# A state-space block's front end interleaved with the states of the sequence ahead, its convolution folded into matmuls

### Which function is being tuned?

```python
def _mamba_fwd(hidden_states, in_proj_w, conv_w, conv_b, x_proj_w, dt_proj_w, dt_proj_b, A_log, D_skip, out_proj_w):
    B, L, _ = hidden_states.shape
    xz = hidden_states @ in_proj_w
    x, z = jnp.split(xz, 2, axis=-1)
    p = D_CONV - 1
    x_ncl = jnp.transpose(x, (0, 2, 1))
    x_conv = lax.conv_general_dilated(x_ncl, conv_w[:, None, :], window_strides=(1,), padding=[(2 * p, p)], feature_group_count=D_INNER, dimension_numbers=('NCH', 'OIH', 'NCH'))[:, :, :L]
    x_conv = x_conv + conv_b[None, :, None]
    x_conv = jax.nn.silu(x_conv)
    x_bld = jnp.transpose(x_conv, (0, 2, 1))
    x_dbl = x_bld @ x_proj_w
    dt_low = x_dbl[..., :DT_RANK]
    Bc = x_dbl[..., DT_RANK:DT_RANK + D_STATE]
    Cc = x_dbl[..., DT_RANK + D_STATE:]
    dt = dt_low @ dt_proj_w + dt_proj_b
    delta = jax.nn.softplus(dt + dt_proj_b)
    A = -jnp.exp(A_log)

    def step(h, inp):
        d, u, b, c = inp
        dA = jnp.exp(d[..., None] * A)
        h = h * dA + (d * u)[..., None] * b[:, None, :]
        y = jnp.einsum('bdn,bn->bd', h, c)
        return (h, y)
    ...
    y = jnp.transpose(ys, (1, 0, 2)) + x_bld * D_skip
    y = y * jax.nn.silu(z)
    return y @ out_proj_w
```

### Which lines change?

- The in-projection's x half and the convolution become four accumulating matmuls per channel tile, with weights multiplied by the tap (made once, on GpSimd) and the input read at four token offsets. VectorE's eight convolution instructions and the evacuation of x go.
- The split into bf16 parts takes two ScalarE copies and two VectorE subtractions on parts of the partitions, in place of seven VectorE instructions.
- The softplus polynomial has degree 8 and is written as four quadratic factors. ScalarE squares (e minus a root's real part), and VectorE adds a constant and multiplies: eight instructions over 512 columns, in place of ten over 1,024.
- The skip is a matmul with a diagonal matrix into the sum over states. The product of delta and u goes to GpSimd.
- The hardware loop is written out into 64 steps (4 sequences of 16 states). The front of sequence b+1 is placed among the states of sequence b, and the end of b-1 among the first states of b. Buffers that live across that are doubled, and the PSUM banks are dealt out anew.

The diff, cut to its core; of the functions printed above only the new lines and those that stay are shown, and the tile declarations are left out:

```diff
 NST, DIN, RANK, CONV = 16, 256, 8, 4
-XPW = RANK + 2 * NST
+BC = 2 * NST
 SHIFT = 2 * (CONV - 1)
-LOG1P = [float(c) for c in np.polynomial.chebyshev.Chebyshev.interpolate(
-    lambda e: np.log1p(e) / e, 9, domain=[0, 1]).convert(kind=np.polynomial.Polynomial).coef]
+LOG1P = np.polynomial.chebyshev.Chebyshev.interpolate(
+    lambda e: np.log1p(e) / e, 8, domain=[0, 1]).convert(kind=np.polynomial.Polynomial)
+LOG1P_LEAD = float(LOG1P.coef[-1])
+LOG1P_QUADS = [(-float(r.real), float(r.imag) ** 2) for r in LOG1P.roots() if r.imag > 0]
+QUADS = len(LOG1P_QUADS)
 def cnt(it, per_unit, j, k=0):
...
         xm = sb("x_main", [P, B, T])
-        xf = sb("x_ffn", [P, B, T + 1])
+        xpad = sb("x_ffn", [P, B, SHIFT + T])
+        xf = xpad[:, :, SHIFT - 1:]
         ident = sb("ident", [P, P])
...
+        MB_IN = (("win", "mb_in_w"), ("cols", "mb_cols"), ("xw", "mb_x_w"), ("dtw", "mb_dt_w"),
+                 ("alog", "mb_alog"), ("wout", "mb_out_w"), ("bc", "mb_bc_pick"))
+        mb_b, mb_c, mb_bu, mb_y = (psum[:, 0, :], psum[:, 1, :]), psum[:, 3, :], psum[:, 2, :], (psum[:, 4, :], psum[:, 5, :])
+        front = (psum[:, 6, :], psum[:, 7, :])
+        dt_ps = (front[1], front[0])
+        out_ps = front[1]
+        bu_ps = [(mb_bu, mb_b[0]), (mb_bu, mb_b[1])]
+        STEPS_M = B * NST
+        def mamba_in(eng):
+            eng.wait_ge(ms["in"], (len(MB_IN) + 1) * 16)
...
         def pe_mamba():
             T_ = nc.tensor
+            mamba_in(T_)
             T_.wait_ge(ln_done[2], B)
+            T_.wait_ge(ms["zero"], 1)
+            T_.wait_ge(ms["weights"], 3)
+            def conv(b, j, taps):
+                if 0 in taps and b > 0:
+                    T_.wait_ge(ms["delta"], 2 * b)
+                    if j == 1 and b > 1:
+                        T_.wait_ge(x_ready, 3 * B + b - 1)
+                for k in taps:
+                    last = T_.matmul(front[j], mb["wt"][:, k, P * j:P * j + P], xpad[:, b, k:k + T],
+                                     start=(k == 0), stop=(k == CONV - 1))
+                if CONV - 1 in taps:
+                    last.then_inc(ms["conv_mm"], 1)
+            def gate(b, j):
+                T_.wait_ge(ms["u_ev"], 2 * b + j + 1)
+                T_.matmul(front[j], mb["win"][:, DIN + P * j:DIN + P * j + P], xf[:, b, 1:1 + T], start=True, stop=True)\
+                    .then_inc(ms["z_mm"], 1)
+            def x_proj(b):
+                T_.wait_ge(ms["u_ev"], 2 * b + 2)
+                T_.wait_ge(ms["z_ev"], 2 * b + 1)
                 for j in range(2):
+                    last = T_.matmul(front[0], mb["xw"][:, j, :], mb["u"][:, j, :], start=(j == 0), stop=(j == 1))
                 last.then_inc(ms["xd_mm"], 1)
+            def dt_proj(b, j):
+                T_.wait_ge(ms["low"], b + 1)
+                if j == 0:
+                    T_.wait_ge(ms["z_ev"], 2 * b + 2)
+                else:
+                    T_.wait_ge(ms["rest"], b + 1)
+                T_.matmul(dt_ps[j], mb["dtw"][:, P * j:P * j + P], mb["xdt"][:, :], start=True, stop=True)\
+                    .then_inc(ms["dt_mm"], 1)
+            def spread(s):
+                b, n = divmod(s, NST)
+                if n == 0:
+                    T_.wait_ge(ms["lo"], b + 1)
+                if s >= 2:
+                    T_.wait_ge(ms["h"], 2 * s - 2)
+                T_.matmul(mb_b[s % 2], mb["bc"][:, n, :], mb["parts"][:, b % 2, :], start=True, stop=True)\
+                    .then_inc(ms["b_mm"], 1)
+                wait(T_, ms["c_ev"], s)
+                T_.matmul(mb_c, mb["bc"][:, NST + n, :], mb["parts"][:, b % 2, :], start=True, stop=True)\
+                    .then_inc(ms["c_mm"], 1)
+            def skip(b):
+                wait(T_, ms["yo"], 2 * b)
                 for j in range(2):
+                    last = T_.matmul(mb_y[j], mb["skip"][:, j, :], mb["u"][:, j, :], start=True, stop=False)
+                last.then_inc(ms["skip_mm"], 1)
+            def state_sum(s, j):
+                T_.wait_ge(ms["hc"], 2 * s + j + 1)
+                T_.matmul(mb_y[j], ident[:, :], mb["hc"][:, s % 2, j, :], start=False, stop=(s % NST == NST - 1))\
+                    .then_inc(ms["y_mm"], 1)
+            def out(b):
+                T_.wait_ge(ms["yo"], 2 * b + 2)
+                T_.wait_ge(ms["delta"], 2 * min(b + 2, B))
                 for j in range(2):
+                    last = T_.matmul(out_ps, mb["wout"][:, j, :], mb["yo"][:, j, :], start=(j == 0), stop=(j == 1))
                 last.then_inc(ms["out_mm"], 1)
+            conv(0, 0, range(CONV))
+            conv(0, 1, range(CONV))
+            gate(0, 0)
+            gate(0, 1)
+            x_proj(0)
+            dt_proj(0, 0)
+            dt_proj(0, 1)
+            spread(0)
+            for s in range(STEPS_M):
+                b, n = divmod(s, NST)
+                if n == 1:
+                    skip(b)
+                if s > 0:
+                    state_sum(s - 1, 0)
+                if s + 1 < STEPS_M:
+                    spread(s + 1)
+                if s > 0:
+                    state_sum(s - 1, 1)
+                if n == 1 and b > 0:
+                    out(b - 1)
+                if b + 1 < B:
+                    if n == 0:
+                        conv(b + 1, 0, (0, 1))
+                    if n == 2:
+                        conv(b + 1, 0, (2, 3))
+                    if n == 3:
+                        conv(b + 1, 1, (0, 1))
+                    if n == 4:
+                        conv(b + 1, 1, (2, 3))
+                    if n == 5:
+                        gate(b + 1, 0)
+                        gate(b + 1, 1)
+                    if n == 6:
+                        x_proj(b + 1)
+                    if n == 7:
+                        dt_proj(b + 1, 0)
+                        dt_proj(b + 1, 1)
+            state_sum(STEPS_M - 1, 0)
+            state_sum(STEPS_M - 1, 1)
+            out(B - 1)
         def act_mamba():
             A_ = nc.scalar
+            mamba_in(A_)
             A_.activation(mb["a"][:, :, :], mb["alog"][:, :, :], ACT.Exp).then_inc(ms["a1"], 1)
+            A_.wait_ge(ms["cols"], 2 + QUADS)
+            def silu(b):
+                A_.wait_ge(ms["conv_mm"], 2 * b + 2)
+                wait(A_, ms["skip_mm"], b)
+                wait(A_, ms["du"], 2 * b)
                 for j in range(2):
+                    A_.activation(mb["u"][:, j, :], front[j], ACT.Silu, bias=mb["cols"][:, j, 0:1]).then_inc(ms["u_ev"], 1)
+                wait(A_, ms["yo"], 2 * (b - 1))
+                for j in range(2):
+                    A_.wait_ge(ms["z_mm"], 2 * b + j + 1)
+                    A_.activation(mb["zs"][:, b % 2, j, :], front[j], ACT.Silu).then_inc(ms["z_ev"], 1)
+            def first_part(b):
                 A_.wait_ge(ms["xd_mm"], b + 1)
+                wait(A_, ms["dt_mm"], 2 * b)
+                A_.activation(mb["xdt"][:, :], front[0][0:RANK, :], ACT.Copy).then_inc(ms["low"], 1)
+                wait(A_, ms["c_mm"], NST * (b - 1))
+                A_.activation(mb["parts"][:, b % 2, :], front[0], ACT.Copy).then_inc(ms["hi"], 1)
+            def middle_part(b):
+                A_.wait_ge(ms["rest"], b + 1)
+                A_.activation(mb["parts"][64:P, b % 2, :], mb["rest"][64:P, :], ACT.Copy).then_inc(ms["mid"], 1)
+            def dt_exp(b, j):
+                A_.wait_ge(ms["dt_mm"], 2 * b + j + 1)
+                A_.activation(mb["rl"][:, j, :], dt_ps[j], ACT.Relu, bias=mb["b2"][:, j:j + 1]).then_inc(ms["relu"], 1)
+                A_.activation(mb["ab"][:, j, :], dt_ps[j], ACT.Abs, bias=mb["b2"][:, j:j + 1]).then_inc(ms["abs"], 1)
+                A_.wait_ge(ms["abs"], 2 * b + j + 1)
+                wait(A_, ms["poly"], 2 * QUADS * b)
+                A_.activation(mb["e"][:, j, :], mb["ab"][:, j, :], ACT.Exp, scale=-1.0).then_inc(ms["exp"], 1)
+            def quad(b, i, j):
+                A_.wait_ge(ms["exp"], 2 * b + j + 1)
+                if i > 0:
+                    A_.wait_ge(ms["poly"], 2 * QUADS * b + 2 * (i - 1) + j + 1)
+                A_.activation(dt_ps[j], mb["e"][:, j, :], ACT.Square, bias=mb["quad"][:, i:i + 1]).then_inc(ms["quad"], 1)
+            def relu_back(b, j):
+                A_.wait_ge(ms["relu"], 2 * b + j + 1)
+                A_.wait_ge(ms["poly"], 2 * QUADS * b + 2 * (QUADS - 1) + j + 1)
+                A_.activation(dt_ps[j], mb["rl"][:, j, :], ACT.Copy).then_inc(ms["quad"], 1)
+            def decay(s):
+                b, n = divmod(s, NST)
+                for j in range(2):
+                    if n == 0:
+                        A_.wait_ge(ms["delta"], 2 * b + j + 1)
+                    if s >= 2:
+                        A_.wait_ge(ms["h"], 2 * s + j - 3)
+                    A_.activation(mb["da"][:, s % 2, j, :], mb["dl"][:, b % 2, j, :], ACT.Exp,
+                                  scale=mb["a"][:, j, n:n + 1]).then_inc(ms["da"], 1)
+                A_.wait_ge(ms["c_mm"], s + 1)
+                wait(A_, ms["hc"], 2 * (s - 1))
```

(197 more changed lines are left out.)

150 lines of the change are left out of this document (5 added, 145 removed).

### What does the profiler show before the change?

One profiled execution on the slowest core, in us unless ns is written; L12 is line 12 of the kernel. 1 busy time (PEld: TensorE's weight loads), 2 busy tenths in 40 slices (PEclk: granted clock), 3 DMA queues, 4 the chain that ended last, 5 costly groups with the idle time before them and its releaser, 6 DMA issues. The chain is left out here.

```text
span 3829.1 us, 153118 instructions
## 1 busy us (share of the span) xinstructions
PE 3454.3 (90%) x62588; PEld 2453.8 (64%) x62588; DVE 3008.5 (79%) x4752; ACT 2702.0 (71%) x7080; POOL 2718.4 (71%) x3091
## 2 busy tenths in 40 slices
PE   8799999999999999985555789999999999999996
PEld 3477777777777777762111267777777777777774
DVE  7688888878788788865888778888878888888884
ACT  2477778777878787763334468787777877787874
POOL 3588787777878787850334488787778787787872
PEclk9899999999999999996888899999999999999998
DMA  1233333333333333320000033233333333333331
GB/s 41 59 74 76 78 81 72 83 74 76 83 74 83 76 77 76 80 60 16 0 0 0 18 72 78 70 87 71 80 78 74 79 76 74 83 78 72 88 71 37
DMA packets 183102, 251.36 MB, mean 66 GB/s; under 512 B 53658, under 2 KB 74782, under 8 KB 182302
## 3 DMA queue, kind: packets, MB, share of 16 engines
q1 hardware_dynamic: 182422, 241.71, 26.5%
HBM read 39.13 MB, written 1.05 MB: 10 GB/s over the span
## 5 line engine op out<-in xcount | busy, mean ns | idle before, releaser
L860 POOL TENSOR_TENSOR qk_rows<-rot_products 128x512 f32<-128x512 f32 x768 | 982.4, 1281 | 213.1 <-DVE rot_products L659 212.2
L659 DVE TENSOR_TENSOR rot_products<-psum,rot_scaled 128x1024 f32<-128x1024 f32 x768 | 936.5, 1219 | 150.0 <-ACT squares L470 123.3
L870 POOL TENSOR_TENSOR qk_rows<-qk_rows,rnorm 128x512 f32<-128x512 f32 x768 | 804.0, 1078 | 15.0
L266 PE MATMUL psum<-wqkv_hi,xs_hi 128*128 128x512 f32 x1152 | 556.8, 483 | 81.3 <-DVE rot_products L659 42.4
L661 DVE TENSOR_REDUCE sumsq<-squares 128x8 f32<-128x512 f32 x768 | 518.6, 675 | 0.0
L470 ACT ACTIVATE squares<-psum 128x512 f32<-128x512 f32 x768 | 488.3, 636 | 41.6 <-PE psum L268 36.7
L478 ACT ACTIVATE v_rows<-psum 128x512 f32<-128x512 f32 x384 | 228.2, 595 | 358.1 <-DMA v_pairs<-v_rows 178.8
L835 POOL TENSOR_TENSOR probs<-probs,rden 128x512 f32<-128x512 f32 x384 | 392.5, 1043 | 103.7 <-DVE rden L709 102.7
L514 ACT ACTIVATE probs<-psum,minus_row_max 128x64 f32<-128x64 f32 x1536 | 457.2, 336 | 5.7 <-DVE minus_row_max L693 5.7
L267 PE MATMUL psum<-wqkv_lo,xs_hi 128*128 128x512 f32 x1152 | 457.3, 397 | 0.8 <-issue 0.8
L328 PEld LDWEIGHTS psum<-probs_t,v_pairs 64*64 64x64 f32 x24576 | 387.7, 135 | 109.5 <-issue 108.9
(11 more groups left out here) (159 smaller groups left out, 6078.8 us busy)
## 6 DMA issues: line engine op xcount, KB each, us to landing
v_pairs<-v_rows SPq DMA_DIRECT2D x3072, 64.0 KB, 2.0
wqkv_staged<-in_Wqkv SPq DMA_DIRECT2D x52, 384.0 KB, 3.5
wo<-in_Wo SPq DMA_DIRECT2D x12, 512.0 KB, 4.7
w<-in_W SPq DMA_DIRECT2D x12, 341.0 KB, 3.4
qk_scale<-in_qk_scale SPq DMA_DIRECT2D x12, 128.0 KB, 3.4
w<-in_W SPq DMA_DIRECT2D x12, 128.0 KB
rot_base<-in_rot SPq DMA_DIRECT2D x2, 512.0 KB, 3.7
out_x<-qk_rows SPq DMA_DIRECT2D x1, 1024.0 KB, 5.1
```

What stands on the lines that cost most here:

```text
L266: nc.tensor.matmul(proj_ps[c % 2], xh, wh, start=True, stop=False)
L659: V.tensor_tensor(m["mm"][:, c % 2, :, :].rearrange("p a (h e) -> p a h e", e=DH), ps, cos_sin, ALU.mult)\
L860: G.tensor_tensor(qk[:, c * CH:(c + 1) * CH].rearrange(half, a=2, e=DH // 2), cos, sin[:, :, ::-1, :], ALU.add)\
L870: G.tensor_tensor(part, part, m["rn"][:, u % 2, HC * c:HC * c + HC].unsqueeze(2) .to_broadcast([P, HC, DH]), ALU.mult).then_inc(S["rot_don ...
```

### What were the times without the change?

| what | value |
|---|---|
| time, median of 3 runs | 3862.81 us (3855.98 to 3873.53) |
| profiled execution, its own time | 3830.92 us |
| span of the profiled execution | 3829.1 us |
| TensorE matmul busy over the span | 3454.3 us (90%) |
| VectorE busy | 3008.5 us (79%) |
| ScalarE busy | 2702.0 us (71%) |
| GpSimd busy | 2718.4 us (71%) |
| granted TensorE clock, mean | 0.963 of full speed |

### Faster or slower?

Run time went down by 2.6%.

The kernel became faster: 3767.81 us (median of 4 runs, 3752.78 to 3773.02) against 3864.4 us before (median of 4), a ratio of 0.9743 with a 95% interval of 0.9706 to 0.978. That is 97 us off. Predicted were 3778 us, 3752 to 3812 us, and a gain of 85 us.

The account below looks back on a forecast made before the run. It took VectorE to pace the states, with the front and end between them exposed; 84 us from three shortened sequences plus a slightly shorter first front gave about 85 us off 3862.8, so 3778 us, range 3752 to 3812.

Parts of the forecast that it names:

- The period of a hidden front: State-space block, three sequences: hiding front and end under the states cuts each from 100 to about 72 us, 84 us saved.
- VectorE's own work there: Front and end work moved under the states: 15 VectorE instructions over 512 columns at 0.69 to 0.74 us, so 11 us.
- Waits inside the order: Interleaved states: some 3 us per sequence where an engine running in program order waits for a front operation.
- the 58 us that the sum started from: States of one sequence: about 58 us, VectorE busy 55.3 of them and its scan waiting for nothing.
- VectorE as the pace of the hidden stretch: States with a front inside: VectorE needs 58 + 11 = 69 us, TensorE 60; ScalarE and GpSimd also have room.
- the light first front: First sequence's front, still exposed: convolution on TensorE, shorter polynomial, more engine crossings; about 40 us instead of 42.
- The other term: Three sequences whose period falls from 100 to about 72 us: 84 us saved, nearly all of the forecast gain.
- The feared other side: Interleaved order: TensorE and ScalarE waits add 16 + 17 us per front, three fronts give back 99 us; 3877 us.

### Why was the prediction right?

**The main cause.** A sequence's front and end used to stand bare between the states of two sequences, 45.4 us each time. Two things took that away, in nearly equal parts when the lighter front is counted first. The front and the end became lighter: with the old order put back and all else kept, the bare gap is 33.2 us, and the state-space block takes 358.4 us instead of 402.5, 44.1 us less. And the lighter front and end were hidden under the states: from 358.4 to 307.8 us, 50.6 us less. In the timed runs that kernel with the old order took 0.9882 of the time before, the changed one 0.9743, each against the kernel before timed beside it. The heavy front under the states was not run, so what the order alone would give is not known.

**The period of a hidden front was right.** The prediction said that the period falls from 100 to about 72 us for three sequences; it measured 69.1, 72.0 and 72.0. VectorE's own work there was sized at 11 us; in the two full sequences it is busy 64.9 us against 54.8 in the bare states, 10 us more. The other terms were off in opposite ways. Waits inside the order were put at 3 us and are 7.1. But the 58 us that the sum started from held some 2.7 us of waiting at the end of the states, for GpSimd's product and the last sum, and most of that goes too. So the terms add up to 72 partly by luck. Some 3 of the 7.1 us are of place in the program and not of work: with two short VectorE subtractions moved behind the scans they stood before, a wait of 2.6 us went and the spacing of the sequences fell from 72.0 to 70.1 and 68.6 us.

**VectorE as the pace of the hidden stretch held, with a limit.** With the polynomial put back on VectorE under the states and ScalarE relieved, the block took 41.3 us more: taking 5 us of work per sequence off ScalarE bought nothing. With the convolution put back on VectorE, though, it took only 7.8 us more: VectorE's work rose by 7.8 us per sequence and its waits fell from 7.1 to 2.1 us. The waits lie in about the first half of a sequence, while the next front's matmuls and silu run; there VectorE does not set the pace alone.

**The step that failed is the light first front.** The prediction gave it "about 40 us instead of 42", 2 us less, gave nothing to the last sequence's end, and so put nearly all of the gain on hiding. The first front takes 31.1 us instead of 37.9, and the last end 6.2 us from the last scan instead of 10: 10.6 us where 2 were forecast. The other term came out as forecast: the three sequences of 100 us lost 86.8 us, and the last sequence's states became 2.6 us longer, since they hold the end of the third, which leaves 84 us. But not all of these 84 us come of hiding: with the old order and the lighter front a sequence already takes 88.5 us instead of 100, 34.5 us in three.

What was mis-sized is the polynomial. The chain crosses engines more often, as the prediction said, but the two channel tiles alternate, so that ScalarE and VectorE work at the same time. From the first polynomial step to the first input it is 8.1 us against 14.8, in fronts left bare; with the old polynomial back, the changed kernel's first front is 37.0 us, so the polynomial is 5.9 of its 6.8 us.

The clock rose in the bare fronts as well: the granted clock, a mean between its levels of 1.2 and 2.4 GHz, is 0.79 to 0.80 of full speed in the bare gaps with the order put back, and was 0.65 to 0.66 in those of the kernel before. Ahead of the x-projection TensorE had idled for 5.7 us while VectorE did the convolution, and one matmul instruction of the x-projection took 1058 ns; now it takes 592 ns. The moved convolution is not needed for that: with the convolution put back on VectorE TensorE idled for 6.4 us in the first front, the gate's matmuls behind it ran at the low level, and the x-projection behind these still took 592 ns. The gate's matmuls, which had stood ahead of the idle time and now stand between it and the x-projection, took the slow part there. What the clock adds to the gain was not measured by itself; between two executions of the same first front, 31.1 and 29.5 us, it makes about 1.6 us.

**The feared other side did not come.** For no gain, TensorE's 16 us and ScalarE's 17 us of each front would have had to stand on top of VectorE's period. In a bare gap ScalarE is busy 16.8 us and TensorE 18.9 us; under the scans, what VectorE feels of that is 7.1 us of waits.

### What carries over to other kernels?

When a serial chain of short operations stands between two stretches that one engine paces, count what a hidden chain costs as the pacing engine's own instructions in it, and then walk the program order of the other engines: a wait of theirs for the chain can reach the pacing engine at once. Here TensorE's wait for the silu made VectorE wait 2.4 us. Where an instruction of the pacing engine waits for the chain, put it behind the work that is ready and not ahead of it; here two instructions moved gave about 9 of 308 us, in one execution. And before giving the gain to the hiding, put the order back alone: a chain that was rewritten to be hidden may have become shorter by itself.

### What did the runs show of the hardware that was not expected?

VectorE and GpSimd slowed each other, but only in some forms. With the old polynomial under the states, a polynomial step with both inputs in SBUF takes 1.22 us alone and up to 2.17 us while GpSimd multiplies two SBUF tiles, and GpSimd's product, 1.27 us, then takes up to 2.25 us. With the convolution back on VectorE, its multiply-add steps, two SBUF tiles of 512 columns, took 0.75 us alone and up to 1.64 us under the states:

```profile
L1430 DVE SCALAR_TENSOR_TENSOR mb_conv_out<-mb_x,mb_conv,mb_conv_out x24: 751/752/1641, 1778.3 to 1980.9; 128x512 f32<-128x512 f32 x24
```

Two SBUF inputs are not the only such form: the convolution's first step, a multiplication by a tap that reads one SBUF tile, took 0.48 us alone and up to 1.31 us. The changed kernel's polynomial steps read one of their two inputs from PSUM; all 32 of them took 0.66 to 0.69 us, 24 of them under the states where GpSimd works, and GpSimd's product never exceeded 1.29 us:

```profile
L1422 DVE SCALAR_TENSOR_TENSOR mb_poly<-psum,mb_poly x24: 662/680/692, 1813.3 to 2024.3; 128x512 f32<-128x512 f32 x24
L1422 DVE SCALAR_TENSOR_TENSOR mb_poly<-psum,mb_dt_exp x8: 666/680/693, 1811.7 to 2010.4; 128x512 f32<-128x512 f32 x8
```

```profile
L1512 POOL TENSOR_TENSOR mb_hc<-mb_h,mb_c x128: 1257/1267/1285, 1822.9 to 2090.5; 128x512 f32<-128x512 f32 x128
```

So that ScalarE writes the squares and the relu to PSUM is probably part of what makes the hidden front cheap: the old polynomial, read from SBUF, lost 4.5 us per sequence in slowing alone.

The Trainium skill's page "SBUF — State Buffer", section "Who interferes with whom", states that a VectorE instruction with two SBUF inputs contends with a GpSimd instruction that reads SBUF, and that one with at most one SBUF input does not outside the two-port modes. The traces agree: the steps with two SBUF inputs stretch and those with a PSUM input do not. Of the two-port modes the page states that whoever issues first has the shared ports for the whole instruction. The runs do not show how the ports are held; the longest polynomial step exceeds the lone one by 0.95 us, less than one whole GpSimd product (1.27 us). A run in which only the place of that input is changed was not made.
